# Layer 2's maximum of two tanh written to SBUF instead of its PSUM bank, masks paced, and new orders on all engines

**Profiler page.** How to read it: one execution, slowest core, us unless ns; L and a number is a source line. 1 busy time by engine, 2 the same in 40 slices (tenths; PEclk the granted TensorE clock), 3 DMA queues, 4 the chain that set the end, 5 groups by cost and what they waited for, 6 DMA issues and landing times.

```text
span 249.5 us, 5743 instructions
## 1 busy us (share of the span) xinstructions
PE 224.6 (90%) x1745; PEld 205.4 (82%) x1745; DVE 222.6 (89%) x795; ACT 192.9 (77%) x616; POOL 169.7 (68%) x248
## 2 busy tenths in 40 slices
PE   6789798999999999999999999999999969897830
PEld 6678697898899889988999989989899959695720
DVE  0399999989999999999999999999999989998940
ACT  2478899997877896498889479784968469979962
POOL 8604117867633976489865579789868976689980
PEclk9999999999999999999999999999999999999996
DMA  6999952111111203010711200001010001200122
GB/s 207 262 218 267 260 119 84 43 45 42 45 45 42 82 8 125 2 43 7 207 45 42 72 16 27 19 1 42 4 42 3 0 3 45 84 3 0 42 84 91
DMA packets 12144, 17.56 MB, mean 70 GB/s; under 512 B 1104, under 2 KB 5968, under 8 KB 12112
## 3 DMA queue, kind: packets, MB, share of 16 engines
q1 hardware_dynamic: 9520, 12.85, 15.9%
q0 software_dynamic: 2304, 4.20, 9.0%
q10 hardware_dynamic: 288, 0.14, 0.2%
HBM read 17.17 MB, written 4.19 MB: 86 GB/s over the span
## 4 chain that ended last, share of the span: by engine, by line
PE 48%; DVE 30%; ACT 12%; issue 4%; DMA 3%; POOL 1%; DVEq 0%; ACTq 0%; POOLq 0%
PE banks L1151 24%; DVE wgt_all L831 9%; PE banks L1091 7%; DVE fstats L882 5%; PE banks L1118 4%; PE banks L1076 4%; DVE fres_all L874 4%; DVE fres_all L862 3%; DMA mask_all<-adj_turned 3%; PE banks L1108 3%; ACT xs_all L662 3%; PE banks L1148 2%; DVE banks L796 2%; ACT wgt_all L635 2%; ACT vals_all L620 2%
## 5 line engine op out<-in xcount | busy, mean ns | idle before, releaser
L530 POOL TENSOR_TENSOR frstd<-fvar,minus_half 128x4 f32<-128x4 f32 x64 | 64.9, 1016 | 32.1 <-DVE fvar L888 24.1
L1151 PE MATMUL banks<-vals_all,wgt_all 128*128 128x129 f32 x512 | 62.6, 276 | 0.8 <-DVE wgt_all L831 0.3
L1151 PEld LDWEIGHTS banks<-vals_all,wgt_all 128*128 128x128 f32 x512 | 59.7, 191 | 2.1 <-issue 0.7
L831 DVE SCALAR_TENSOR_TENSOR wgt_all<-banks,gain,mask_all 128x256 f32<-128x256 f32 x128 | 52.5, 470 | 2.8 <-PE banks L1108 2.8
L525 POOL TENSOR_TENSOR xb_all<-xs_all,bias_cen 128x256 f32<-128x256 f32 x60 | 42.4, 728 | 10.0 <-ACT xs_all L662 7.7
L882 DVE BATCH_NORM_STATS2 fstats<-fres_all 128x6 f32<-128x256 f32 x128 | 48.0, 417 | 0.3
L662 ACT ACTIVATE xs_all<-fres_all,frstd 128x128 f32<-128x128 f32 x124 | 39.3, 405 | 6.4 <-POOL frstd L530 6.4
L1151 PE MATMUL banks<-xs_all,wgt_all 128*128 128x128 f32 x256 | 31.7, 277 | 0.5 <-DVE wgt_all L839 0.3
L1118 PE MATMUL banks<-fxT,fxTa 128*128 128x256 f32 x128 | 30.6, 382 | 1.3 <-ACT fxTa L629 1.2
L1151 PEld LDWEIGHTS banks<-xs_all,wgt_all 128*128 128x128 f32 x256 | 29.9, 192 | 1.5 <-issue 0.9
L600 ACT COPY fxT<-banks 128x256 f32<-128x256 f32 x64 | 20.7, 379 | 10.9 <-PE banks L1076 7.3
(11 more groups left out here) (89 smaller groups left out, 408.4 us busy)
## 6 DMA issues: line engine op xcount, KB each, us to landing
xT_all<-x_turned SPq DMA_DIRECT2D x16, 256.0 KB, 3.0
x_all<-x_laid SPq DMA_DIRECT2D x16, 256.0 KB, 3.2
mask_all<-adj_turned POOLq DMA_DIRECT2D x16, 256.0 KB, 15.8
out<-xs_all SPq DMA_DIRECT2D x16, 256.0 KB, 2.2
bias<-biases_laid SPq DMA_DIRECT2D x1, 128.0 KB, 15.1
w_pack<-W_and_columns ACTq DMA_DIRECT2D x1, 68.0 KB, 3.2
w_fast<-W_turned ACTq DMA_DIRECT2D x1, 64.0 KB, 3.6
w_nat<-in_L_gnn_W SPq DMA_DIRECT2D x1, 64.0 KB, 12.1
```

What stands on the lines that cost most here:

```text
L530: nc.gpsimd.tensor_tensor(frstd[:, int(l), slot(n), :], fvar[:, int(l), slot(n), :], minus_half[:, :, :], ALU.pow).then_inc(fast_pool[k], 1)
L831: last = nc.vector.scalar_tensor_tensor(out=wgt(u)[:, c, :], in0=place(f"rows{l}", u), scalar=gain[:, u, c, 1:2], in1=maskT(u)[:, c, :], o ...
L1151: last = nc.tensor.matmul(place(f"out{l}", u)[:, b * width:(b + 1) * width], wgt(u)[:, c, b * P:(b + 1) * P], (vals if l in "01" else xs)( ...
```

**Old kernel.**

- time, median of 3: 252.98 us (251.24 to 256.91)
- profiled execution: time: 251.35 us
- profiled execution: span: 249.5 us
- PE busy: 224.6 us (90%)
- DVE busy: 222.6 us (89%)
- ACT busy: 192.9 us (77%)
- POOL busy: 169.7 us (68%)
- chain that ended last, by engine: PE 48%, DVE 30%, ACT 12%, issue 4%, DMA 3%

**Task.**

```
# layers 0 and 1: attention over the edges (adj != 0)
e = leaky_relu(s_src[:, :, None] + s_dst[:, None, :])      # slope 0.2
alpha = softmax(where(adj == 0, -big, e));  y = alpha @ h
# layer 2: scores of node pairs, masked by the relation
e_r = leaky(einsum('bid,bjd->bij', x * a_r, x))            # r = 0..3
alpha = sigmoid(where(adj == r + 1, e_r, -inf));  y = alpha @ x + bias
# layer 3: sum over relations of (adj == r + 1) @ x @ W_r, + bias
x = layernorm(x + y)                                       # after each layer
```

**Modification.**

`larger` writes the maximum into `wgt` in SBUF instead of the score's bank, `alpha` reads it there, and the score's bank is free after `larger` ("umax") instead of after `alpha`. `copy_xTa` gets a wait for PE's transposes of its team, as it can now stand ahead of the copy `xT2`; the bank of `xT2` is free after whichever of its readers comes last. The cast of mask 0 is issued ahead of `minus_half` and the identity, and the cast of mask n waits until the layer 0 weights of team n - 6 are made. The final test of the inputs (`judge`) has a place of its own in DVE's list. The orders of all engines and the table of banks are new, and with them some steps change their engine: low parts of teams 1, 8, 12, 14, 15 go from POOL to DVE, 12 of the `fscale` steps from DVE to POOL, the bias additions of bias2:1 and bias3:14 leave DVE and bias3:5 comes to it, norm2:13, norm2:14 and norm3:15 come to DVE and norm2:15 leaves it, and some `norm1`, `xTa` and `var` steps change between ACT, POOL and DVE.

The diff, with the long tables cut:

```diff
@@ -54,6 +54,7 @@
 K = 8
 H = 2
 TEAMS = 16
+AHEAD = 6
 X_IN, XT_IN, MASK, XS, FXT, FXTA, VALS, WGT, SG, FRES, XB = 4, 3, 16, 6, 7, 5, 6, 7, 2, 9, 5
@@ -61,115 +62,115 @@
     "sp": (
-        "xT:0 x:0 xT:1 xT:2 x:1 x:3 x:2 weights:0 weights:1 weights:2 xT:3 xT:4 xT:5 x:4 x:5 x:6 xT:6 xT:7 xT:8 x:7 "
...
+        "xT:0 xT:1 x:0 x:1 weights:0 xT:2 x:2 x:3 weights:2 xT:3 xT:4 weights:1 x:4 xT:5 x:5 xT:7 xT:6 x:6 xT:9 x:8 x:7 "
...
     "pe": (
-        "h0:0 h0:1 rows0:0 dT0:0 dT0:1 rows0:1 h0:2 top0:0 top0:1 dT0:2 rows0:2 top0:2 out0:0 out0:1 out0:2 xT1:0 "
-        "turn:0 xT1:1 h1:0 h1:1 xT1:2 dT1:0 rows1:0 dT1:1 h1:2 rows1:1 top1:0 dT1:2 top1:1 rows1:2 top1:2 h0:3 out1:0 "
...
+        "h0:0 h0:1 dT0:0 rows0:0 dT0:1 top0:0 top0:1 rows0:1 out0:0 out0:1 turn:0 xT1:0 h0:2 h1:0 xT1:1 dT0:2 dT1:0 "
+        "rows0:2 h1:1 h0:4 dT1:1 top0:2 top1:0 dT0:4 top1:1 rows1:1 rows1:0 out0:2 out1:0 top0:4 h0:3 xT1:2 rows0:4 "
...
     "act": (
-        "seen:0 gains0:0 gains0:1 seen:2 gains0:2 v0:0 v0:1 vals0:0 vals0:1 seen:1 v0:2 vals0:2 seen:3 xT1:0 seen:5 "
-        "xT1:1 seen:8 gains1:0 xT1:2 gains1:1 seen:15 seen:6 v1:0 gains1:2 v1:1 vals1:0 seen:4 v1:2 vals1:1 gains0:3 "
...
+        "gains0:0 seen:0 gains0:1 v0:0 vals0:0 seen:1 v0:1 vals0:1 seen:5 seen:2 var0:0 xT1:0 seen:4 gains0:2 xT1:1 "
+        "gains1:0 var0:1 seen:3 gains1:1 v0:2 vals0:2 v1:0 seen:7 vals1:0 v1:1 seen:6 vals1:1 seen:8 gains0:4 xT1:2 v0:4 "
...
     "dve": (
-        "logits0:0 logits0:1 weight0:0 peak0:0 peak0:1 logits0:2 dmax0:0 dmax0:1 peak0:2 weight0:2 weight0:1 rsum0:0 "
-        "dmax0:2 rinv0:0 res0:0 rsum0:1 stats0:0 rinv0:1 centre:0 res0:1 rsum0:2 centre:1 rinv0:2 stats0:1 res0:2 "
...
+        "logits0:0 logits0:1 peak0:0 peak0:1 dmax0:0 weight0:0 dmax0:1 weight0:1 rsum0:0 centre:0 rinv0:0 res0:0 "
+        "stats0:0 rsum0:1 centre:1 rinv0:1 res0:1 logits0:2 logits1:0 stats0:1 peak0:2 peak1:0 weight0:2 logits1:1 "
...
     "pool": (
-        "mask:0 mask:2 mask:1 mask:3 mask:5 mask:8 mask:15 mask:6 mask:4 mask:11 mask:10 mask:14 mask:7 mask:9 mask:12 "
-        "mask:13 var0:0 pow0:0 var0:1 pow0:1 var0:2 pow0:2 pow1:0 pow1:1 bias2:0 norm1:1 xTa:0 pow1:2 norm1:2 bias2:2 "
-        "pow0:3 xTa:2 pow2:0 bias3:0 low:0 pow0:4 pow2:1 bias3:1 low:1 var0:5 pow0:5 pow1:3 bias2:3 var0:6 pow0:6 "
-        "pow1:4 var2:2 pow2:2 bias2:4 bias3:2 xTa:4 low:2 pow0:7 var3:0 pow3:0 pow2:3 bias3:3 low:3 var0:8 pow0:8 "
...
+        "mask:0 mask:1 mask:5 mask:2 mask:4 mask:3 mask:6 mask:7 pow0:0 pow0:1 mask:8 fscale:0 pow0:2 pow1:0 mask:10 "
+        "norm1:0 bias2:0 pow1:1 fscale:2 mask:9 norm1:1 bias2:1 xTa:1 pow0:4 pow0:3 pow1:2 bias2:2 var2:0 pow2:0 var2:1 "
+        "xTa:2 bias3:0 low:0 fscale:3 mask:11 mask:12 pow2:1 fscale:4 bias3:1 var0:5 pow0:5 pow1:3 norm1:3 bias2:3 "
+        "pow0:6 mask:13 pow2:2 bias3:2 pow1:4 fscale:6 low:2 var3:0 bias2:4 var0:7 mask:14 pow3:0 pow0:7 var2:3 xTa:4 "
+        "pow2:3 var0:8 pow0:8 bias3:3 fscale:7 low:3 mask:15 var3:1 pow3:1 pow2:4 bias3:4 low:4 pow1:6 pow1:5 fscale:8 "
+        "bias2:5 var0:9 pow0:9 pow1:7 bias2:6 var3:3 pow3:3 pow1:8 norm1:7 var3:2 pow3:2 bias2:7 var2:5 pow2:5 low:5 "
...
 BANKS = {
-    "h0": "01 23 67 67 54 02 57 23 35 43 50 43 13 46 54 62",
-    "xT2": "6 1 5 0 1 6 6 6 1 2 0 5 4 4 5 3",
-    "score": "54 71 04 01 05 67 21 54 60 02 03 62 51 32 14 20",
+    "h0": "01 23 54 50 73 07 65 75 10 20 56 01 14 40 61 02",
+    "xT2": "0 4 1 5 5 5 2 4 7 4 3 7 0 5 3 2",
+    "score": "37 41 03 72 43 56 27 60 73 67 43 52 04 10 34 42",
...
@@ -214,7 +215,7 @@
 UP_SQUARE = UP * UP
 
 
-COUNTS = {"pe": counts("pe", apart=("turn",)), "act": counts("act"), "dve": counts("dve", apart=("centre",)), "pool": counts("pool", apart=("mask",))}
+COUNTS = {"pe": counts("pe", apart=("turn",)), "act": counts("act"), "dve": counts("dve", apart=("centre", "judge")), "pool": counts("pool", apart=("mask",))}
 
 
 def at(engine, name, u):
@@ -505,15 +506,18 @@
 
         @block.gpsimd
         def _(pool):
+            def cast_mask(l, n, k):
+                if n >= AHEAD:
+                    pool.wait_ge(fast_dve[(n - AHEAD) % K], at("dve", "weight0", final(n - AHEAD)))
+                nc.gpsimd.dma_start(mask_all[:, pair(n, MASK), :, :], adj_turned[n]).then_inc(fast_mask_in[n], 16)
+
             nc.gpsimd.memset(zero[:, :], 0.0).then_inc(zero_set, 1)
+            cast_mask("", 0, 0)
             nc.gpsimd.memset(minus_half[:, :, :], -0.5).then_inc(ident_set, 1)
             pool.wait_ge(zero_set, 1)
             nc.gpsimd.affine_select(out=ident[:, :], in_=zero[:, :], compare_op=ALU.not_equal, fill=1.0,
                                     base=0, pattern=[[-1, P]], channel_multiplier=1).then_inc(ident_set, 1)
             pool.wait_ge(ident_set, 2)
-            def cast_mask(l, n, k):
-                nc.gpsimd.dma_start(mask_all[:, pair(n, MASK), :, :], adj_turned[n]).then_inc(fast_mask_in[n], 16)
-
             def biases(l, n, k):
                 pool.wait_ge(bias_cen_set, 4)
                 normer = doer(f"norm{int(l) - 1}", n)
@@ -565,7 +569,7 @@
                 nc.gpsimd.tensor_tensor(fscale[:, slot(n), :], vals_all[:, pair(n, VALS), :, D], frstd[:, 0, slot(n), :], ALU.mult).then_inc(fast_pool[k], 1)
 
             steps = {"mask": cast_mask, "bias": biases, "pow": powers, "low": low_part, "var": variances, "fscale": scales, "xTa": scale_xTa, "norm": normalize}
-            for step, l, n in order("pool"):
+            for step, l, n in order("pool")[1:]:
                 steps[step](l, n, n % K)
 
             pool.wait_ge(redo_set, 1)
@@ -623,6 +627,7 @@
 
             def copy_xTa(l, n, k):
                 act.wait_ge(w0_in, 16)
+                act.wait_ge(fast_pe[k], at("pe", "xT2", final(n)))
                 if n >= FXTA:
                     act.wait_ge(fast_pe[(n - FXTA) % K], at("pe", "agg", final(n - FXTA)))
                 for u in graphs(n):
@@ -793,7 +798,7 @@
                 for u in graphs(n):
                     dve.wait_ge(fast_act[k], at("act", "sigmoid", u))
                     scored = place("score", u).rearrange("p (b n) -> p b n", b=NB)
-                    nc.vector.tensor_tensor(scored, scored, wgt(u), ALU.max).then_inc(fast_dve[k], 1)
+                    nc.vector.tensor_tensor(wgt(u), scored, wgt(u), ALU.max).then_inc(fast_dve[k], 1)
 
             def logits(l, n, k):
                 dve.wait_ge(fast_pe[k], at("pe", f"h{l}", final(n)))
@@ -835,8 +840,7 @@
             def alpha(l, n, k):
                 for u in graphs(n):
                     dve.wait_ge(fast_dve[k], at("dve", "umax", u))
-                    scored = place("score", u).rearrange("p (b n) -> p b n", b=NB)
-                    nc.vector.scalar_tensor_tensor(out=wgt(u), in0=scored, scalar=1.0, in1=maskT(u), op0=ALU.add, op1=ALU.mult).then_inc(fast_dve[k], 1)
+                    nc.vector.scalar_tensor_tensor(out=wgt(u), in0=wgt(u), scalar=1.0, in1=maskT(u), op0=ALU.add, op1=ALU.mult).then_inc(fast_dve[k], 1)
 
             def row_sums(l, n, k):
                 dve.wait_ge(fast_pe[k], at("pe", f"out{l}", final(n)))
@@ -919,14 +923,13 @@
             sequence = order("dve")
             centres = [projection_centre, projection_copy, output_centre, bias_centres]
             projection_weights()
-            judged = max(q for q, step in enumerate(sequence) if step[:2] == ("logits", "1"))
-            for q, (step, l, n) in enumerate(sequence):
+            for step, l, n in sequence:
                 if step == "centre":
                     centres[n]()
-                    continue
-                steps[step](l, n, n % K)
-                if q == judged:
+                elif step == "judge":
                     judge()
+                else:
+                    steps[step](l, n, n % K)
 
             for k in range(K):
                 dve.wait_ge(fast_pool[k], total("pool", k))
@@ -1042,14 +1045,15 @@
                         "rows0": (fast_dve, "dve", "weight0"), "out0": (fast_dve, "dve", "res0"),
                         "xT1": (fast_act, "act", "xT1"), "h1": (fast_act, "act", "vals1"),
                         "rows1": (fast_dve, "dve", "weight1"), "out1": (fast_dve, "dve", "res1"),
-                        "score": (fast_dve, "dve", "alpha"),
+                        "score": (fast_dve, "dve", "umax"),
                         "agg": (fast_act, "act", "agg")}
 
             def emptied_by(phase, n):
                 if phase in freed_by:
                     return freed_by[phase]
                 if phase == "xT2":
-                    return (fast_act, "act", "xTa" if doer("xTa", n) == "act" else "xT2")
+                    readers = ["xT2"] + (["xTa"] if doer("xTa", n) == "act" else [])
+                    return (fast_act, "act", max(readers, key=lambda step: at("act", step, final(n))))
                 return (fast_dve, "dve", f"res{phase[-1]}")
 
             def bank_free(phase, u):
```

**Forecast.** The prediction took VectorE and TensorE together as the bound where the change acts. Start -2.0, masking -2.5, bank -0.5, moved work +2.5 and orders -2.0 made -4.5 us, from 252.98 to 248.5 us, range 244.5 to 252.8.

**Effect.** Run time went up by 3.5%.

The change made the kernel slower: 261.28 us median of 10 runs (259.24 to 261.94) against 253.48 us of the kernel before in the same sessions, ratio 1.0348 with a 95% interval of 1.0306 to 1.0391. The profiled execution took 260.16 us with a span of 257.6 us.

What follows compares the result with a forecast made beforehand.

Steps and rivals of the forecast that it cites:

- about 60 ns less for each of 32 maskings, 2.5 us off: Masking on VectorE: reading the maximum from SBUF instead of the bank saves about 60 ns each, plus something for the write.
- The way to the other side: VectorE steps with all operands in SBUF contend with GpSimd: maskings 10 us more together, 259 us; slower by over 2% 0.07.
- 2.0 us off at the start: First 15 us: gains ahead of ScalarE's mask square, first mask's transfer ahead of the identity, later masks not crowding queues: -2.0 us.
- Work moved costs 2.5 us net: Steps moved to and from VectorE: +4.4, +2.2 and -2.6 us, some filling idle time, so +2.5 us net.
- The further 2 us that the new orders were to win in the middle and at the end: New orders pack the middle and last stretch better: -1 us for the middle, -1 us for the end.
- 0.5 us for the earlier bank: Score's bank returns to TensorE one masking (0.7 us) earlier; as TensorE is full, perhaps 0.5 us off.

Runs made afterwards that it cites:

- the title's part alone: Kernel before with only the maximum written to SBUF and the masking reading it there, orders and banks of before: 256.15 us, ratio 1.012.

**Why the prediction was wrong.**

The prediction said 248.5 us (244.5 to 252.8). The kernel took 261.3 us. The main cause, shown: the masking (the step of VectorE that adds 1 to the maximum of the two tanh and multiplies by the mask) now has two inputs in SBUF, and it and the instructions of GpSimd wait for each other. With the masking replaced by an operation of the same length with one SBUF input, all else as in the new kernel, the time was 254.79 us against 261.08 us on the same chip: 6.3 of the roughly 8 us. In the old orders, where only the maximum went to SBUF, executions of like granted clock had spans of 253.7 to 254.7 us instead of 249.4 to 249.6: 4 to 5 us from this one edit.

1. The step that failed: "about 60 ns less for each of 32 maskings, 2.5 us off". It set a 128x128 step that reads the bank (343 ns) against a different instruction with only one tensor input in SBUF (280 ns). For the masking the median was 681 ns before and 682 ns after. No saving, and the mean rose to 755 ns, with single ones of 1220 ns: 2.4 us more on VectorE. The Trainium skill, page "VectorE: DVE Perf Modes", section "The TRN2 errata — SBUF-src ops pay a fixed extra latency per instruction", gives VectorE 120 cycles ahead of a PSUM source and 58 ahead of an SBUF source, by which (an estimate from that page at its 0.96 GHz) some 65 ns would go. The trace does not agree for this two-input operation.

2. The way to the other side, that steps with all operands in SBUF contend with GpSimd, was named, but held unlikely (0.07) and seen too narrowly. The prediction priced it as a fixed 0.3 us for each masking on VectorE, from a 128x256 addition of 548 ns; at the rate of that row it would be 0.4 us each and 13 us, and it took 4 us off for a start that the forecast itself put at 2. So its 259 us came near the measured 261.3 by luck: the contention was right, its size and its place were not. The row was a mean of four (410, 475 median, 834 at most): the spread spoke for a wait, not for a rate, and so did the small product of two SBUF inputs in the same trace (154 ns median, 1084 at most). The larger cost fell on GpSimd, whose additions and powers the change only puts in another order: the additions rose from 739 to 2067 ns at most, the powers from 1048 to 1990 ns. With the title's part alone in the old orders GpSimd was busy for 9.6 us more with the same 248 instructions. GpSimd was busy for 68% before and held 1% of the chain that ended last; after it held 16%, as the scaling of a layer norm waits for its power. The Trainium skill, page "SBUF — State Buffer", section "Who interferes with whom", says that "A DVE instruction with two SBUF inputs contends with a GpSimd instruction that reads SBUF", and calls the port pair that the two share an exclusive lock. The traces agree: 1220 ns on one side and 2067 ns on the other, and with the second SBUF input of the masking gone no stand-in above 689 ns, no addition above 848 ns and no power above 1133 ns.

3. A part of the loss went through TensorE's clock, which the prediction does not mention. In the profiled execution two additions on GpSimd took 2.75 us instead of 1.43, TensorE had nothing for 1.94 us up to 89.84 us, and the granted clock was 0.50 (1.2 GHz) up to about 96 us: sixteen products took 3.62 us instead of 1.95, and 3.0 us of the span went there. That the contention caused this half clock is not shown. With the second SBUF input gone TensorE still had nothing for 1.32 us at that place; with the casts' wait and the new start taken out as well, half clock followed that gap too (the same products took 3.30 us); and a second profiled execution of the new kernel had the gap of 1.95 us without half clock behind it, had it between 25 and 30 us instead, and was no faster (span 258.4 us). All 18 recorded executions of the new kernel had a mean clock of 0.983 or less, the kernel before had 0.971 to 0.990. So some 3.7 us between the two profiled executions with and without the second input are waiting, and the 3.0 us at half clock may in part be chance.

4. "2.0 us off at the start" was wrong. The first cast put ahead of the identity delayed it by 1.05 us (VectorE's first step at 2.56 us, 1.51 before), and with it TensorE's first products and the logits (8.06 us, 7.01 before). Gains ahead of the squaring gave back a part: the first layer 0 weights came at 11.35 us, 10.95 before. With the identity first again they came at 9.75 us, so the new order of the start is worth 1.2 us and the early cast costs 1.6. The kernel with the identity first took 261.34 us, no less, on a chip where the new kernel itself was not run: TensorE then waited 1.82 us for an input, and its clock was 0.50 from 22.4 to 32.6 us.

5. "Work moved costs 2.5 us net" had the right sign and did not matter as it was put. VectorE was busy for 8.8 us more, of which 2.5 are the maskings. With 8.5 us of low parts and variances back on GpSimd VectorE was busy for 6.9 us less, and the kernel took 260.3 us, 1 us less. VectorE was not the one limit that a 98% busy share suggested. The further 2 us that the new orders were to win in the middle and at the end were not seen on balance: without the masking's contention the kernel was still 1.4 us above the kernel before at like clock.

6. "0.5 us for the earlier bank" was not seen in the old orders (the title's part alone made them 1.2% slower on balance). To the new orders the early bank is worth more: with the maximum and the release put back the kernel took 268.7 us, ratio 1.050 instead of 1.035, though the maskings no longer waited for GpSimd. In that run each masking also stood directly behind its maximum, so the two are not apart.

What stays open: how the rest of the change, 1.4 us at like clock, divides among new orders, moved work, start and paced casts, and what decides where the clock falls. Taking the casts' wait out gave 259.3 us on another chip, with a ratio of 1.014, which is between 2 and 5 us less as one goes by times or by ratios. With the contention gone, taking it and the new start out gave 255.88 us against 254.79, at lower clocks.

**What to carry to other kernels.**

Before moving an operand of a VectorE step from PSUM to SBUF, count how many of its tensor inputs then lie in SBUF: at two, it and GpSimd wait for each other, and the price has to be looked for on GpSimd and on what waits for GpSimd. Look at the maximum beside the median of the few such instructions that a trace already has; a maximum of several times the median speaks for a wait on the other engine. An early release of a bank counts only in orders that use it: leave both as they are, and put in a stand-in of the same length that lacks the one suspected property. And compare executions with the same mean granted clock before a few microseconds are put down to a cause.

**What the hardware showed beyond that.**

A 128x4 scaling of one SBUF input on VectorE seems to wait for GpSimd too: one of the six variances (153 ns at least, 197 median) took 1576 ns, beside two additions on GpSimd that ran from 45.13 us for 1.41 us:

```profile
44.99 1.58 DVE L896 TENSOR_SCALAR fvar<-fstats 128x4 f32<-128x4 f32 x1
```

```profile
45.13 1.41 POOL L529 TENSOR_TENSOR xb_all<-xs_all,bias_cen 128x256 f32<-128x256 f32 x2
```

GpSimd ran at its undisturbed length here, and VectorE's step ended only with the second addition. What lets VectorE pass between two instructions of GpSimd, and what not, no run here tells.
